# One-core graph layer on Trainium2: five products from high and low halves, one edge ring through the stages, stages written out

## The edit

- Queries, `w1`, `w2` and `w_root` become three fp32r products each (high by high, high by low, low by high). The halves of the node features are made in the front and go through DRAM (`xs_dram`, twice the bytes of `xT_dram`); those of the normed rows and of the hidden units are made in mix: a second ScalarE activation for each half written, and a VectorE subtraction (`tlow`, `wlow`).
- One ring, one set of one-hot buffers and one set of semaphores go through all stages; gathers take their indices straight from `src_t`, and the first four start in the front. One-hot inputs become f16.
- The loops over groups are written out, so waits are on constants.
- Mix takes 7 supergroups a group (98), gnn 10 (110).

```diff
-SGI = 8
-MIX_SG = SGI * (GROUPS + 2)
+MIX_E = 7
+GNN_E = 10
+GNN_EARLY = 7
+MIX_SG = MIX_E * (GROUPS + 2)
...
-        iota_w = sb(edgew, "iota_w", [P, W])
-        dst_rel = sb(edgew, "dst_rel", [P, NCH + LEAD * CPS])
+        iota_w = sb(edgew, "iota_w", [P, W], F16)
+        dst_rel = sb(edgew, "dst_rel", [P, NCH], F16)
...
# front, GpSimd: also the low halves of wq, w1 and the transposed rows, and the first gathers
+                    pool.wait_ge(xT_saved, t)
+                    pool.tensor_tensor(xsb[:, c % 2, 1, :, cut], xTf[:, (t - 1) % 2, :, :], xsb[:, c % 2, 0, :, cut].bitcast(F32),
+                                       ALU.subtract).then_inc(lowT_ready, 1)
...
+            for t in range(RING):
+                edges.gather(pool, t)
...
# front, ScalarE
-                nc.scalar.copy(xnT[:, :, t * P:(t + 1) * P], psT[:, t % 2, 0:K2 * P].rearrange("p (k n) -> p k n", k=K2)
+                nc.scalar.copy(xTf[:, t % 2, :, :], src)
+                nc.scalar.copy(xsb[:, c % 2, 0, :, j * P:(j + 1) * P], src).then_inc(xT_saved, 1)
...
+class Edges:
+    def gather(self, pool, t):
+        if t >= RING:
+            pool.wait_ge(self.summed, t + 1 - RING)
+        for c in range(CPS):
+            pool.indirect_dma_start(
+                out=self.ring[:, t % RING, c, :], out_offset=None, in_=self.table[:, :],
...
-    plan = """t0 E ln20 t1 ln21 w10 q0 w11 E norm20 norm21 qphi0 q1 w12 E qphi1 den0 w13 out0 w14 E den1 divide0 w15 E
-              divide1 w16 w17 E residual0 residual1 out1 wo0 wo1 wo_sum0 wo_sum1 ln10 w20 E ln11 norm10 norm11 w21 w2_sum0
-              w22 E w23 w2_sum1"""
+    plan = """t0 t1 q0 E q1 E ln20 tlow0 ln21 tlow1 w10 norm20 norm21 qphi0 w11 E wlow0 qphi1 w12 wlow1 den0 w13 wlow2 out0 den1
+              w14 E wlow3 divide0 w15 wlow4 w16 divide1 wlow5 w17 wlow6 residual0 wlow7 residual1 out1 wo0 wo1 wo_sum0 wo_sum1
+              ln10 ln11 w20 E norm10 norm11 w21 E w2_sum0 w22 E w23 w2_sum1"""
...
# mix, ScalarE: hidden units twice
+                nc.scalar.activation(fh[:, s % 2, 0:n], psF[:, pos % F, 0:n], ACT.Relu, bias=colb[:, B1 + s:B1 + s + 1])
+                nc.scalar.activation(ff_s[:, 0, s, 0:n], psF[:, pos % F, 0:n], ACT.Relu, bias=colb[:, B1 + s:B1 + s + 1]
+                                     ).then_inc(f_saved, 1)
...
# mix, VectorE
+                    elif what == "wlow":
+                        dve.wait_ge(f_saved, position("w1", g, s) + 1)
+                        nc.vector.tensor_tensor(ff_s[:, 1, s, 0:n], fh[:, s % 2, 0:n], ff_s[:, 0, s, 0:n].bitcast(F32), ALU.subtract
...
# mix, TensorE
-                        for k in range(FF // P):
-                            last = nc.tensor.matmul(psN[0:SUB, p, s % 2, :], ffh[:, k, s * SUB:(s + 1) * SUB],
-                                                    w2[:, k, :], start=(k == 0), stop=(k == FF // P - 1))
+                        for k in range(FT):
+                            for fp, wp in PARTS:
+                                last = nc.tensor.matmul(psN[0:SUB, p, s % 2, :], ff_s[:, fp, k, s * SUB:(s + 1) * SUB],
+                                                        w2[:, wp, k, :], start=(k == 0 and (fp, wp) == PARTS[0]),
+                                                        stop=(k == FT - 1 and (fp, wp) == PARTS[-1]))
...
# gnn, TensorE: root products of the next group ahead of those by w_rel, with an edge step between
-                for k in range(K2):
-                    nc.tensor.matmul(psF[:, m % F, 0:GN], w_root[:, k, m * P:(m + 1) * P], xT[:, k, :], start=(k == 0), stop=False)
+                for k in range(K2):
+                    for wp, xp in PARTS:
+                        nc.tensor.matmul(psF[:, m % F, 0:n], w_root[:, wp, k, m * P:(m + 1) * P], xs[:, xp, k, 0:n],
+                                         start=(k == 0 and (wp, xp) == PARTS[0]), stop=False)
```

More of the change, by code:

```diff
@@ L238, in front_phase @@
         table_out = [sem(ctx, f"table_out{n}") for n in range(2)]
-        xT_out = sem(ctx, "xT_out")
+        xs_out = [sem(ctx, f"xs_out{n}") for n in range(2)]
+        raw_in = [sem(ctx, f"mix_raw_in{n}") for n in range(2)]
+        raw_high = sem(ctx, "mix_raw_high")
+        raw_low = sem(ctx, "mix_raw_low")
+        lowT_ready = sem(ctx, "lowT_ready")
         rest_ready = sem(ctx, "rest_ready")
@@ L382, in _ @@
                     normalize(s)
-                if s + T < TILES:
-                    stats(s + T)
+                for j in ((), (), (), (0, 1), (2, 3), (4, 5), (6,))[s % T]:
+                    t = (s // T + 1) * T + j
+                    if t < TILES:
+                        stats(t)
                 if 2 <= s < TILES + 2:
@@ L618, in mix_phase, with position @@
         block = ctx.enter_context(nc.Block())
+        w2_raw = rows_sum[:].rearrange("p n j d -> p (n j d)")
+        places = [(GS, {"first": True})] + [(GS, {})] * (GROUPS - 1) + [(TAIL, {"last": True})]
+        orders = [mix_order(ns, **place) for ns, place in places]
+        def position(what, g, s):
+            g, s = (g - 1, s) if what in ("q", "den") else (g, s)
+            if g < 0:
+                return s + (K2 if what == "den" else 0)
+            return g * FPG + FIRST + product_positions(orders[g])[what, s]
@@ L670, in _, with load_split @@
-            with pool.Fori(0, GROUPS + 2) as g:
-                body(g)
+            def load_split(g):
+                if g:
+                    pool.wait_ge(f_saved, position("q", g - 1, K2 - 1) + 1)
+                n = width(g)
+                pool.dma_start(xs[:, :, :, 0:n], io["xs_dram"][:, :, :, g * GN:g * GN + n].bitcast(F32R)).then_inc(xs_in, 16)
+            load_split(0)
+            load_split(1)
+            for t in range(RING, MIX_SG + RING):
+                edges.gather(pool, t)
+                g, s = divmod(t - RING, MIX_E)
+                if s == 1 and 1 <= g < GROUPS:
+                    load_split(g + 1)
@@ new lines, in hidden @@
+            def hidden(g, s):
+                n = width(g)
+                pos = position("w1", g, s)
+                act.wait_ge(f_ready, pos + 1)
+                if g and s == 0:
+                    act.wait_ge(w2_ready, g * NP)
+                if g * FT + s >= 2:
+                    act.wait_ge(ff_low, g * FT + s - 1)
+                nc.scalar.activation(fh[:, s % 2, 0:n], psF[:, pos % F, 0:n], ACT.Relu, bias=colb[:, B1 + s:B1 + s + 1])
+                nc.scalar.activation(ff_s[:, 0, s, 0:n], psF[:, pos % F, 0:n], ACT.Relu, bias=colb[:, B1 + s:B1 + s + 1]
+                                     ).then_inc(f_saved, 1)
@@ L710, in _ @@
             for s in range(K2):
-                queries(0, s, s, s % F)
+                queries(0, s)
             for s in range(K2):
-                divisors(0, s, K2 + s, (K2 + s) % F)
+                divisors(0, s)
+            act.wait_ge(w2_in, 16)
+            nc.scalar.copy(w2[:, 0, :, :].rearrange("p t d -> p (t d)"), w2_raw).then_inc(w2_high, 1)
             for p in range(NP):
                 first_norm(0, p)
-            def body(g, ns, **place):
-                n = ns * SUB
-                order = mix_order(ns, **place)
-                at = product_positions(order)
-                for what, s in order:
-                    pos, bank = (g * FPG + FIRST + at[what, s], (FIRST + at[what, s]) % F) if (what, s) in at else (None, None)
+            act.wait_ge(w2_low, 1)
@@ L723, in body @@
+            for g in range(GROUPS + 1):
+                for what, s in orders[g]:
                     if what == "q":
-                        queries(g + 1, s, pos, bank)
+                        queries(g + 1, s)
                     elif what == "den":
-                        divisors(g + 1, s, pos, bank)
+                        divisors(g + 1, s)
                     elif what == "t":
-                        act.wait_ge(x_t, PRE + g * NP + s + 1)
-                        act.wait_ge(f_ready, PRE + g * FPG + FIRST)
@@ new lines, in _ @@
+                attention_sum(0, p)
+            norm(0, GS, 0, ln1_ready)
+            norm(0, GS, 1, ln1_ready)
+            dve.wait_ge(w2_high, 1)
+            nc.vector.tensor_tensor(w2[:, 1, :, :].rearrange("p t d -> p (t d)"), w2_raw,
+                                    w2[:, 0, :, :].rearrange("p t d -> p (t d)").bitcast(F32), ALU.subtract).then_inc(w2_low, 1)
+            for t in range(MIX_E):
+                edge_step(t)
+            for g in range(GROUPS + 1):
+                ns, n = width(g) // SUB, width(g)
+                for what, s in orders[g]:
+                    if what == "edges":
+                        edge_step((g + 1) * MIX_E + s)
@@ L890, in body @@
                     elif what == "qphi":
-                        queries(g + 1, s, g * FPG + FIRST + at["q", s])
+                        queries(g + 1, s)
                     elif what == "divide":
-                        divide(g + 1, s, g * FPG + FIRST + at["den", s])
+                        divide(g + 1, s)
```

(159 more changed lines are left out.)

888 lines of the change are left out of this document (386 added, 502 removed).

## The program it belongs to

```python
# graph part: sum of neighbours, then an LSTM cell from a zero state
agg = segment_sum(xn[src], dst, 6250)
h = relu(agg @ W_rel + b_rel + xn @ W_root)               # 256 -> 512
i, _, g, o = split(h @ W_ih.T + b_ih + b_hh, 4)           # 512 -> 4 * 512
gnn = (sigmoid(o) * tanh(sigmoid(i) * tanh(g))) @ W_fc + b_fc
# mix part: linear attention (8 heads, phi(v) = v + 1 if v > 0 else exp(v)), feed-forward net
q, k, v = xn @ Wq + bq, xn @ Wk + bk, xn @ Wv + bv
y = layernorm(xn + linear_attention(phi(q), phi(k), v) @ Wo + bo) * ln1_g + ln1_b
mix = layernorm(y + relu(y @ W1 + b1) @ W2 + b2) * ln2_g + ln2_b     # 256 -> 1024 -> 256
x = x + gnn + mix
# expert part: two experts are chosen for all nodes
z = layernorm(x); f = experts(z)
out = x + layernorm(f + z) * gamma + beta
```

## Baseline

| | |
|---|---|
| median of 3 runs | 1871.78 us (1869.13 to 1876.97) |
| profiled execution, its own time | 1881.77 us |
| its span | 1880.0 us |
| busy share of the span | TensorE 88%, VectorE 57%, GpSimd 56%, ScalarE 33% |
| mean granted clock of TensorE | 0.951 |

### One profiled run, no edit

How to read it: one execution, slowest core, us unless ns; L and a number is a source line. 1 busy time by engine, 2 the same in 40 slices (tenths; PEclk the granted TensorE clock), 3 DMA queues, 4 the chain that set the end, 5 groups by cost and what they waited for, 6 DMA issues and landing times. The chain is left out here.

```text
span 1880.0 us, 31832 instructions
## 1 busy us (share of the span) xinstructions
PE 1658.5 (88%) x9842; PEld 1251.0 (67%) x9842; DVE 1076.0 (57%) x2749; ACT 621.4 (33%) x1131; POOL 1048.1 (56%) x1062
## 2 busy tenths in 40 slices
PE   5883699999999999469999999999999974999996
PEld 4771466666666666347777777787777763888885
DVE  7764466666666666333343443343443343899998
ACT  3540233333333333132322222322223223544453
POOL 3234777777776777355665555655556302566553
PEclk9996799999999999779999999999999996999998
DMA  6653334444444433352443333433334202011111
GB/s 211 234 177 115 112 110 117 119 119 122 119 120 116 124 116 106 99 182 82 122 122 108 93 109 99 133 111 103 102 100 116 83 28 78 22 44 44 48 47 47
DMA packets 113531, 200.11 MB, mean 106 GB/s; under 512 B 15594, under 2 KB 82000, under 8 KB 113232
## 3 DMA queue, kind: packets, MB, share of 16 engines
q0 software_dynamic: 39936, 109.11, 20.4%
q1 hardware_dynamic: 73551, 90.47, 14.8%
HBM read 160.62 MB, written 38.89 MB: 106 GB/s over the span
## 5 line engine op out<-in xcount | busy, mean ns | idle before, releaser
L1291 POOL DMA_INDIRECT g_ring<-table_dram,g_stage x384 | 384.1, 1000 | 283.8 <-PE psG L1520 165.6
L665 POOL DMA_INDIRECT ring<-table_dram,stage x448 | 438.8, 980 | 166.1 <-issue 126.0
L1560 PE MATMUL psF<-h_split,w_ih 128*128 128x500 f32 (+1 forms) x1872 | 437.4, 386 | 2.0 <-DVE h_split L1403 2.0
L1560 PEld LDWEIGHTS psF<-h_split,w_ih 128*128 128x128 f32 x1872 | 334.2, 188 | 62.1 <-DVE h_split L1403 2.5
L1783 POOL TENSOR_TENSOR hg_split<-hg,hg_split 128x500 fp32r<-128x500 f32 (+1 forms) x104 | 145.2, 1406 | 124.4 <-ACT hg_split L1811 113.2
L1018 PE MATMUL psF<-x1T,w 128*128 128x500 f32 (+1 forms) x416 | 188.5, 587 | 14.8 <-ACT x1T L732 14.8
L1030 PE MATMUL psN<-w,ffh 128*125 128x256 f32 x800 | 184.2, 386 | 14.0 <-DVE ya L840 14.0
L1030 PEld LDWEIGHTS psN<-w,ffh 128*125 128x125 f32 x800 | 148.9, 190 | 39.3 <-issue 18.1
L1896 PE MATMUL psF<-z_split,e 128*128 128x500 f32 (+1 forms) x624 | 149.3, 385 | 15.9 <-DVE z_split L1826 15.9
L1907 PE MATMUL psN<-e,hg_split 128*125 128x512 f32 x400 | 145.4, 401 | 5.3 <-POOL hg_split L1783 4.1
L1386 DVE TENSOR_TENSOR accT<-accT,psG 128x80 f32 x96 | 22.9, 239 | 213.6 <-PE psG L1520 193.2
(11 more groups left out here) (190 smaller groups left out, 2647.0 us busy)
## 6 DMA issues: line engine op xcount, KB each, us to landing
ring<-table_dram,stage POOLq DMA_INDIRECT x448
xin<-in_x SPq DMA_DIRECT2D x7, 896.0 KB, 6.0
xn_dram<-xnb SPq DMA_DIRECT2D x7, 896.0 KB, 7.7
table_dram<-xhl SPq DMA_DIRECT2D x7, 896.0 KB, 8.2
xT_dram<-xnT SPq DMA_DIRECT2D x7, 896.0 KB, 10.0
g_ring<-table_dram,g_stage POOLq DMA_INDIRECT x384
xng<-xn_dram SPq DMA_DIRECT2D x12, 500.0 KB
s_dram<-yb SPq DMA_DIRECT2D x12, 500.0 KB
```

The costliest lines, as they stand in the source:

```text
L665: pool.indirect_dma_start(out=ring[:, r, c, :], out_offset=None, in_=io["table_dram"][:, :], in_offset=bass.IndirectOffsetOnAxis(ap=stage[ ...
L1291: pool.indirect_dma_start(out=ring[:, r, c, :], out_offset=None, in_=io["table_dram"][:, :], in_offset=bass.IndirectOffsetOnAxis(ap=stage[ ...
L1560: last = nc.tensor.matmul(psF[:, pos % F, 0:n], w_ih[:, wp, k, x * DH + m * P:x * DH + (m + 1) * P], h_s[:, xp, k, 0:n], start=(k == 0 and ...
```

## Forecast, written ahead of the run

TensorE was taken to bound the kernel where the change acts, with VectorE becoming mix's limit. 1872 - 68 (mix) - 18 (gnn) - 8 (boundary) + 8 (front) = 1786 us, 8 in 10 between 1735 and 1838.

## Timing with the edit

The changed kernel took 1969.07 us (median of four) against 1871.41 us. The profiled execution has a span of 1965.3 us at a mean granted clock of 0.925 (before: 1880.0 us, 0.951).

What follows compares the result with a forecast made beforehand.

Steps and rivals of the forecast that it cites:

- VectorE becomes the limit, and a group should take about 35 us: In mix: VectorE at 32 us a group, TensorE 28 to 29; 13.5 groups at 5 us less give 68 us.
- The way to slower that the forecast named: In mix: VectorE's new work adds to its waits, a group takes 47 us, the kernel about 1940 us; slower 0.06.
- The saving on TensorE: Three fp32r products for one f32: 37 us from w1, 40 from w2, 10 from queries, 21 from root.
- Gnn: In gnn, where TensorE is busy 594 of 600 us: cheaper root products offer 21 us, the stage gives 18 us.
- The front: Before the first query: extra copies, subtractions and stores cost about 8 us.
- The boundary to gnn: Between mix and gnn: TensorE's 34.7 us wait for its first tile shrinks by 8 us.
- the running ring: Into gnn: together with the earlier load it should give 8 us.

## Review

### Why the prediction was wrong

It forecast 1786 us (1735 to 1838); the kernel took 1969 us.

**The main cause** is the splitting of w1 and w2, the two feed-forward products in mix. With only those two products put back to f32 the kernel took 1854.5 us, 0.9894 of the time before, where the whole change had 1.0486: the splits cost 111 us, and all the rest of the change together gains about 20 us.

**The step that failed** is "VectorE becomes the limit, and a group should take about 35 us". It took a group of mix to last as long as its busiest engine. A group took 45.2 us between transposes before (not the 40 us from which the forecast started, with mix read as 230 to 780 us; its first query product ran at 160.0 us and its first transpose at 206.7), so VectorE's base was 204.97 / 300 x 45.2 = 30.9 us, not 25.5. After, a group took 50.7 us, with VectorE busy 210.32 / 300 x 50.7 = 35.5 us and TensorE 39.7 us. Neither is full. What sets the group is a chain that goes from engine to engine in one fixed order: hidden units (ScalarE), subtraction and division (VectorE), attention output (TensorE). Ten steps more on VectorE lengthened that chain. TensorE waited 56.2 us for the division (3.2 before) and 31.8 us for the rows' low half, and its granted clock from 400 to 700 us fell from 0.99 to 0.90. The way to slower that the forecast named, VectorE's new work adding to the waits, is what happened: +5.5 us a group, where it had put +7. The forecast had given slower a chance of 0.06.

**Time and place.** With VectorE subtracting 8 of 500 columns of each hidden low half, every wait left in, the kernel took 33 us less; with those steps and their waits dropped 28 us less again; with the rows' low halves dropped as well another 42 us less, 1865.3 us. So of the 111 us, about 103 hang on VectorE's ten added steps a group. Of the 61 us for the hidden units at least 12, and at most 28, are their waits and place in the order and not their time: the shortened subtractions still took 168 ns each, 16 us in all.

**Waits and clock.** Against the last of these runs, without VectorE's steps for either low half, TensorE waited 64 us longer in the changed kernel ahead of the attention's output products and w1 (56.2 and 34.1 us against 21.3 and 5.0), and the same products were busy 33 us longer (72.5 and 162.9 us against 51.5 and 150.5). So about a third of the loss is TensorE running slower after it had waited; its granted clock from 400 to 700 us was 0.90 in the one and 0.98 in the other.

**The saving on TensorE was smaller than forecast, and could not be had.** The forecast set an f32 product of 500 columns at 933 ns and three fp32r ones at 729, 0.78 of it, and took 37 us from w1 (200 times 0.2 us is 41) and 40 from w2. With VectorE's added steps away w1 took 150.5 us for 179.1 and w2 156.9 for 184.2, 0.84 and 0.85 of it. The two prices had come from runs of different lengths: w1's f32 products ran mostly four records in a row, the fp32r ones of w_ih twelve and more, and a longer run is cheaper by the record (fp32r with VectorE's added steps away: 1.60 us for 6 in a row, 4.31 for 18). Two products in a row took 1.84 us as f32 and 1.60 us as three fp32r each, 0.87. The Trainium skill ("FP8 and Floating Point Precision", section TensorE Precision Notes) counts four passes for a true FP32 product. By that, an estimate for three passes is 0.75, and these runs show 0.84 to 0.87. TensorE's work fell from 40.1 us a group with f32 products to 36.8, about 41 us in 12.5 groups where 77 were forecast. And even without VectorE's added steps a group took 42.6 us against 41.8 us: the difference became waiting. Part of it is ScalarE's, which still wrote every normed row twice: TensorE waited 25.2 us for that ahead of its transposes, 14.4 us with f32 products. ScalarE's doubled activations were not taken away alone.

**Gnn came out at its number, in part by luck.** TensorE is full there (597 of 600 us), no new halves are made there on engines that it waits for, and the stage fell by 18.4 us where 18 were forecast, with 14 supergroups more. But the root and w_rel products of a group, from the start of the first to the start of what follows, took 12.08 us before and 5.42 + 5.51 us after, where an edge step stands behind each part (before, then after):

```profile
1040.40 1.84 PE L1530 MATMUL psF<-xT_tile,w_root 128*128 128x500 f32 x4
...
1052.48 3.83 PE L1572 MATMUL psN<-w_fc,hl 128*125 128x256 f32 x17
```

```profile
1141.96 5.58 PE L1516 MATMUL psF<-g_xs,w_root 128*128 128x500 f32 x24
1147.38 0.57 PE L605 MATMUL psG<-oh,ring 128*128 128x40 f16 x16
1147.79 5.66 PE L1524 MATMUL psF<-acc_split,w_rel 128*128 128x500 f32 x24
1153.30 0.57 PE L605 MATMUL psG<-oh,ring 128*128 128x40 f16 x16
```

That is 1.15 us a group, about 14 us in 12 groups, where 21 were forecast from the root products. Another 6.5 us come from the half group at the end, whose root and w_rel products now take 250 columns where they took 500 (12.1 us before, 5.6 after), and 4.7 from shorter waits ahead of the edge sums; 14 edge steps more cost about 0.42 us each, 6 us. The forecast had neither of the two gains.

**The front was mis-sized:** +45.1 us to the first query, where +8 was forecast. With the first 16 gathers issued in mix instead of at the front's end the first query came at 187.6 us instead of 205.1 and the kernel took 0.0105 of the time before less, 20 us. The front's last reduction stood behind their issue. Of the other 27.6 us some 11 us are the load of the split features, issued at 176.1 us in that run and awaited until 187.6, where the features used to lie in SBUF. About 17 us are the loop over row tiles (the last key features came at 154.1 us, before at 137.4). With GpSimd's clearing and weight halves moved behind that loop, and its reduction ahead of the gathers, the last key features came at 147.9 us and the kernel took only 6 us less, so 6 of the 17 us are that work; what paces the rest of the loop is not settled.

**The boundary to gnn** cost 6.7 us instead of giving 8. The features did come earlier: ahead of the first root product 4.8 us passed after the weights were split before, and 0.3 us after. But splitting the weights, now with those of root, took 3.9 us more, and the stage's first loads were issued 20.4 us after the last w2 product, where it had been 13.0. GpSimd was still issuing gathers for gnn when VectorE's last step of mix ended at 885.6 us:

```profile
889.69 0.95 POOL L579 DMA_INDIRECT ring<-table_dram,src_t  x1 [0.30 <-issue]
897.58 0.79 POOL L1128 DMA_DIRECT2D g_xs<-xs_dram  x1 [6.93 <-POOLq L663]
```

So the running ring, which was to help here, seems to hold up the end of mix as it did that of the front; no run moved these gathers.

Also open: why a group took 41.8 us with w1 and w2 in f32 and 45.2 us before. TensorE's work was 40.1 us a group for 42.0 and its waiting 1.7 for 3.2; one edge step fewer, cheaper queries, the new order and the written-out stages were not tried apart.

### What to carry to other kernels

A cheaper product is worth its saving where its engine is full and nothing is added to the engines it waits for (gnn: about 14 of the 18 us by which the stage fell), and can cost time where the engine stands at 87 to 93% in a chain with others. Before adding steps to another engine's fixed order, follow the chain through one period of the timeline and see which later step each new one delays; busy shares don't show it. Take the price of a product from runs as long as those it will stand in. Work moved across a stage's end holds up that end: sixteen prefetches ahead of a stage's last reduction cost 20 us.

### What the runs showed of the hardware

A tiny VectorE instruction can be held for the whole of a GpSimd one. In the kernel after, VectorE on 7 elements a partition, beside GpSimd's clearing of `accT`:

```profile
16.98 5.39 DVE L376 TENSOR_SCALAR var<-mv 128x7 f32<-128x7 f32 x1
```

```profile
16.92 5.42 POOL L334 MEMSET accT<- 128x6290 f32 x1
```

The same instruction with the clearing moved behind the tile loop:

```profile
17.30 0.17 DVE L376 TENSOR_SCALAR var<-mv 128x7 f32<-128x7 f32 x1
```

It took 5.39 us beside the clearing and 0.17 us without. The Trainium skill has this ("SBUF — State Buffer", section Who interferes with whom): VectorE in its two-port modes, which a `tensor_scalar` may enter, and GpSimd exclude each other for the whole instruction. The trace agrees: both end within 0.03 us of each other. Moving GpSimd's work made a new collision elsewhere: in that run a pair of 128-column `tensor_scalar` took 4.81 us beside the weights' low half, where it had taken 0.46 us.

After a wait TensorE's next products are dear. The 16 attention output products of one group took 6.07 us after 5.21 us idle in the kernel after, and 3.72 us after 1.08 us idle in the run without either low half. The two stretches (length, busy us of PE, PEld, DVE, ACT and POOL, granted clock, DMA share, GB/s), the kernel after first:

```profile
578.50:584.60 6.10, 6.07 (x16) 4.57 (x16) 6.00 (x10) 1.24 (x2) 0.00 (x0) 0.60 0.00 0
```

```profile
524.50:528.30 3.80, 3.72 (x16) 2.92 (x16) 3.69 (x7) 0.26 (x1) 2.89 (x4) 1.00 0.36 104
```

The granted clock was 0.60 in the first, so mostly the lower of TensorE's two levels, 1.2 GHz, and 1.00 in the second, 2.4 GHz.
